# Moving the weighted sums of the second attention ahead of the keys' projection and of two transposes

**Profiler page.** How to read it: one execution, slowest core, us unless ns; L and a number is a source line. 1 busy time by engine, 2 the same in 40 slices (tenths; PEclk the granted TensorE clock), 3 DMA queues, 4 the chain that set the end, 5 groups by cost and what they waited for, 6 DMA issues and landing times. The chain is left out here.

```text
span 2707.1 us, 49260 instructions
## 1 busy us (share of the span) xinstructions
PE 2369.6 (88%) x15548; PEld 1781.3 (66%) x15548; DVE 1493.9 (55%) x3596; ACT 1353.2 (50%) x3222; POOL 1263.7 (47%) x1320
## 2 busy tenths in 40 slices
PE   7799996895899999399999999999979966999993
PEld 4333333663899999266666666667667846999993
DVE  6677773773455555266565665656525643555551
ACT  3577774221455555256565655566602113555551
POOL 1000000576477888433333333333305673888885
PEclk9799998997899999699999999999989987999996
DMA  3334441333687887421111111111145435777875
GB/s 102 123 122 133 128 136 60 117 139 127 170 175 167 177 172 167 87 77 53 44 56 47 50 57 44 54 54 47 57 144 184 147 126 149 168 166 179 174 167 101
DMA packets 239794, 314.48 MB, mean 116 GB/s; under 512 B 26006, under 2 KB 197610, under 8 KB 239496
## 3 DMA queue, kind: packets, MB, share of 16 engines
q1 hardware_dynamic: 173256, 206.70, 24.3%
q0 software_dynamic: 64000, 103.31, 18.2%
q10 hardware_dynamic: 2368, 2.33, 0.3%
HBM read 138.23 MB, written 157.45 MB: 109 GB/s over the span
## 5 line engine op out<-in xcount | busy, mean ns | idle before, releaser
L1574 POOL TENSOR_SCALAR hb_pr<-hb_pr,hb_rec 128x128 f32<-128x128 f32 (+3 forms) x512 | 263.9, 532 | 424.2 <-DVE hb_rec L1766 424.1
L1717 ACT ACTIVATE hb_pr<-hb_p_s,hb_nmax 128x128 f32<-128x128 f32 (+3 forms) x512 | 265.4, 525 | 221.5 <-DVE hb_nmax L1762 221.5
L1422 POOL DMA_INDIRECT token_rows<-ea_y,ea_token x160 | 260.6, 1629 | 88.7 <-issue 51.9
L1422 POOL DMA_INDIRECT token_rows<-eb_y,eb_token x160 | 261.6, 1635 | 83.9 <-issue 48.2
L795 DVE TENSOR_REDUCE ha_nmax<-ha_p_s 128x1 f32<-128x512 f32 x256 | 174.9, 690 | 87.5 <-PE ha_p_s L661 86.6
L1762 DVE TENSOR_REDUCE hb_nmax<-hb_p_s 128x2 f32<-128x256 f32 (+3 forms) x256 | 204.4, 820 | 12.2 <-PE hb_p_s L1640 5.9
L1653 PE MATMUL hb_p_t<-k_ident,hb_pr 128*128 128x128 f32 x1280 | 178.8, 279 | 28.3 <-POOL hb_pr L1574 21.0
L195 POOL TENSOR_TENSOR ma_ln_rstd<-ma_ln_var,k_mhalf 128x4 f32<-128x4 f32 x8 | 8.3, 1042 | 409.3 <-DVE ma_ln_var L179 409.2
L1653 PEld LDWEIGHTS hb_p_t<-k_ident,hb_pr 128*128 128x128 f32 x1280 | 140.9, 141 | 70.4 <-issue 31.5
L736 ACT ACTIVATE ha_pt<-ha_p_t 128x512 f32<-128x512 f32 x256 | 146.3, 598 | 68.8 <-PE ha_p_t L677 67.0
L1665 PE MATMUL hb_p_o<-hb_pt,hb_v 128*64 128x512 f32 (+3 forms) x1024 | 154.1, 444 | 0.8 <-ACT hb_pt L1735 0.8
(11 more groups left out here) (397 smaller groups left out, 6492.5 us busy)
## 6 DMA issues: line engine op xcount, KB each, us to landing
ea_w<-in_L_ffn_w SPq DMA_DIRECT2D x96, 256.0 KB
eb_w<-in_L_ffn_w SPq DMA_DIRECT2D x96, 256.0 KB
expert_in<-ha_blank SPq DMA_DIRECT2D x32, 722.5 KB, 4.6
ea_xin<-expert_in SPq DMA_DIRECT2D x32, 722.5 KB
expert_in<-hb_blank POOLq DMA_DIRECT2D x32, 722.5 KB, 4.8
eb_xin<-expert_in SPq DMA_DIRECT2D x32, 722.5 KB
heads_b_out<-hb_o SPq DMA_DIRECT2D x64, 256.0 KB, 2.0
mb_oT<-heads_b_out SPq DMA_DIRECT2D x8, 2048.0 KB, 9.2
```

Source lines behind the costliest of these rows:

```text
L1422: eng.indirect_dma_start(T["xs"], bass.IndirectOffsetOnAxis(ap=token[x.p][:, i:i + 1], axis=0), y[x.p % 2][:, i, :], None, bounds_check=TO ...
L1574: ins = eng.tensor_scalar(pr[x.p % 2][:, h, part], pr[x.p % 2][:, h, part], rec[:, t, h:h + 1], 1.0, ALU.mult, ALU.mult)
L1717: ins = eng.activation(pr[x.p % 2][:, h, part], p_s[t % 2][:, h, 0:(t + 1) * P], ACT.Exp, bias=nmax[:, t, h:h + 1], accum_out=sums[:, t, h ...
```

**Old kernel.**

- Time, median of 3 runs: 2706.4 us (2705.98 to 2707.99)
- Profiled execution: 2708.71 us, span 2707.1 us
- TensorE matmul, whole span: 2369.6 us busy (88%)
- VectorE / ScalarE / GpSimd, whole span: 55% / 50% / 47%
- Second attention, results `o` copied out: 1173.2 to 1965.5 us, 64 of them
- TensorE matmul in 1200 to 1400 us: 193.28 of 200 us busy, granted clock 1.00

**Reference program.**

```python
q = jnp.einsum('BSE,EHK->BSHK', x, w_q)
k = jnp.einsum('BSE,EHK->BSHK', x, w_k)
v = jnp.einsum('BSE,EHK->BSHK', x, w_v)
logits = jnp.einsum('BSHK,BMHK->BSHM', q, k) / math.sqrt(64)
probs = jax.nn.softmax(logits + mask, axis=3)
out = jnp.einsum('BSHM,BMHK->BSHK', probs, v)
return jnp.einsum('BSHK,EHK->BSE', out, w_o)
```

**Patch.** On TensorE the weighted sums come right after the scores of tiles 2 and 3; the keys' projection and the transposes of tiles 0 and 1 follow them. On ScalarE the list is put in the same order: both exponentials, then the copy of the weighted sums, then the keys' copy, then the copies of the transposes. VectorE's and GpSimd's lists stay as they are, and every instruction keeps its size and its waits.

```diff
--- before.py
+++ after.py
@@ -1695,12 +1695,12 @@
                 if x := head(1):
                     scores(x, 2)
                     scores(x, 3)
+                if x := head(2):
+                    weighted(x)
                 if x := head(0):
                     keys(x)
                 if x := head(1):
                     turned(x, (0, 1), 0)
-                if x := head(2):
-                    weighted(x)
                 if (y := item(1)) and u % TURN == 1:
                     residual_turned(y, head(1))
                 if x := ahead:
@@ -1736,18 +1736,19 @@
                                    ACT.Copy).then_inc(turned_act, 1)
                 if x := head(1):
                     exponentials(x, 2)
+                if x := head(1):
+                    exponentials(x, 3)
+                if x := head(2):
+                    eng.wait_ge(o_psum, x.n + 1)
+                    wait(eng, o_stored[x.p % 2], (x.turn * (R // 2) + x.p // 2) * 16)
+                    eng.activation(o[x.p % 2][:], p_o[:], ACT.Copy).then_inc(o_copied, 1)
                 if x := head(0):
                     eng.wait_ge(k_psum, x.n + 1)
                     eng.activation(ks[x.p % 2][0][:], p_j[:], ACT.Copy).then_inc(k_high, 1)
                 if x := head(1):
-                    exponentials(x, 3)
                     eng.wait_ge(t_psum, x.n * 3 + 1)
                     eng.activation(pt[x.p % 2][:, 0, 0, 0:2 * P], p_t[:, 0, 0:2 * P], ACT.Copy)
                     eng.activation(pt[x.p % 2][:, 0, 1, P:2 * P], p_t[:, 0, 2 * P:3 * P], ACT.Copy).then_inc(turned_act, 1)
-                if x := head(2):
-                    eng.wait_ge(o_psum, x.n + 1)
-                    wait(eng, o_stored[x.p % 2], (x.turn * (R // 2) + x.p // 2) * 16)
-                    eng.activation(o[x.p % 2][:], p_o[:], ACT.Copy).then_inc(o_copied, 1)
                 if (y := item(1)) and u % TURN == 1:
                     i, at = height(y)
                     eng.wait_ge(ht_psum, unit(y) + 1)
```

**Outcome.** The edit cost 2.0% of the run time.

The changed kernel takes 2762.07 us (median of 4 runs, 2756.05 to 2766.26) against 2707.19 us (4 runs, 2705.98 to 2710.81): ratio 1.0198, 95% interval 1.0182 to 1.0215, so 49 to 58 us slower. The profiled execution took 2760.88 us, with a span of 2759.3 us.

What follows compares the result with a forecast made beforehand. The prediction took TensorE to set the pace; 28 + 22 + 19 us of new waits less 25 us of stall gave about 44 us more, so 2750 us, 2736 to 2760 in 8 of 10 cases.

Steps and rivals of the forecast that it cites:

- main cause: Ordinary slots: values wait for the keys' readout, covered only by 0.75 us of transposes; about 0.87 us each, 28 us in 32.
- TensorE sets the pace: Ordinary slots of this stage: TensorE's work follows without a gap, so whatever makes it wait is paid in full.
- the transposes' stall for GpSimd's scaling of the softmax goes: Layernorm slots: transposes of tiles 0 and 1 no longer wait, about 1.5 us in each of 16; 21 to 25 us saved.
- The values wait there too: Layernorm slots: ScalarE reaches the keys late, so an estimated 1.2 us of wait each, 19 us in 16 slots.
- The residual's transposes: Slots after a layernorm: they also wait for VectorE's copies of tiles 0 and 1; about 1.4 us, 22 us in 16 slots.
- the rest has slack: Everything outside the ordinary, layernorm and after-layernorm slots was claimed to have slack; no time was added for it.
- The strongest way to the other side: Keys' readout covered after all by earlier copies, only the stall's 21 us go: about 2686 us; faster had chance 0.05.

Runs made afterwards that it cites:

- run 13: Not a label: part of "run 13 times", said of the unchanged kernel before, which went from 2700.51 to 2712.8 us beside the experiments.

**Why the time was missed though the mechanism held.**

The forecast was 2750 us, 2736 to 2760 in 8 of 10 cases; measured were 2762 us. The direction and the main cause held, the sum left things out.

**The main cause.** In the changed order only 0.75 us of transposes lie between the keys' projection and that of the values, which writes the same PSUM buffer, where 3.05 us of transposes and weighted sums lay before. The readout of the keys, a ScalarE copy and then a VectorE subtraction, ends 3.01 us after the keys start in both kernels. TensorE now stands and waits for it: 39.7 us in 46 slots. A slot is one step of the pipeline, in which a pair of heads comes in; ordinary ones hold neither a layernorm nor the transposes of its result. Run with the same order but the values in another buffer, the ordinary slot fell from 12.99 back to 12.20 us (12.17 before) and the time to 2731 us; with the keys' projection alone put back ahead of the sums, the time was 2700 us, 62 us below the changed kernel. The Trainium skill's page "PSUM — Partial Sum Buffer", section "Specifications (TRN2)", gives 8 banks of 512 fp32 values per partition; by their shapes this kernel's PSUM tiles fill all of them, so the experiment borrowed the weighted sums' bank and added none; no run here shows that limit itself.

**TensorE sets the pace, so each wait is paid in full:** right. Ordinary slots grew by 0.82 us, with 0.87 forecast; over 32 slots this is 26.2 us (28 forecast).

**In the slots with a layernorm the transposes' stall for GpSimd's scaling of the softmax goes:** right, 19.7 us in 13 slots became nothing. The values wait there too, as forecast, 1.15 us in most of these slots with 1.2 estimated, so a slot kept little of it, 13.89 to 13.39 us: 6.6 us less in 13 slots. The forecast had a net gain of 6 (19 us of new wait against 25 us of stall), and that it came so near is luck: both terms were counted for 16 slots, and the 25 us are more than the 21.0 us that the profile before shows for this stall in all.

**The residual's transposes (of a layernorm's result, in the slot after it) wait for VectorE's copies of tiles 0 and 1:** right in size per slot, 1.41 us with 1.4 forecast, but it was counted for 16 slots; the steady part of the pipeline has 13, so 18.3 us and not 22.

These three together give 37.9 us (44 forecast), that is 2744 us, less than was measured. **The step that failed is "the rest has slack", with the sum made of three kinds of slots alone.** Two pieces lay outside it, and the forecast had no term for either:

- The two slots where the loop jumps back grew from 14.84 and 14.60 to 18.07 and 18.11 us, 6.7 us in all. TensorE's gaps there are together no longer than before (2.28 us against 2.63 at the first jump), but the granted clock behind them was 0.66 over 10 us, where it had stayed at 1.00. A second trace of the changed kernel had 16.59 and 18.21 us; with the keys' projection put back the two slots took 14.54 and 14.69 us.
- The end of the stage, where no values are projected any more and the last pairs run out, took 4.4 us more in both traces. Of this 3.3 us are waits, 7.6 against 4.3, among them 1.5 us of the next scores for the same readout of the keys.

With these the change costs 49 us in the first trace, which on the 2706 us before would be 2755 us and inside the range; that too many slots were counted had hidden part of what was left out.

**The rest is spread between runs, which the range left too little room for.** In the first trace the stage also started 5.5 us late; in a second trace of the same kernel it started at the same time as before the change, and that execution took 2754.91 us. The kernel before, run 13 times beside the experiments, went from 2700.51 to 2712.8 us. How much of the median of 2762 us is such a late start can't be said, since one of its four executions was traced.

**The strongest way to the other side,** that the readout would be covered and only the stall's 21 us would go, didn't come about: nothing began earlier than the counted chain allowed.

**What to carry to other kernels.**

Where one PSUM buffer serves several products in turn, the work put between two of them is cover for the readout of the first: count the readout from the rows (here 3.01 us from the product's start) and keep that much other work behind it. Moving a long piece ahead to hide one stall can bare another; here the useful half of the change was to move the transposes alone behind the weighted sums (2700 us against 2706, a gain of 2 to 9 us by its interval), and the costly half was to take the keys along. In a loop's sum, count the slots at the jump and in the drain by themselves, and the steady ones by their true number.

**What the runs showed of the hardware that was not expected.**

Where the loop jumps back, TensorE has a gap that the profile puts down to issue, and its length depends on the order of the work. At the first jump it was 1.06 us in the kernel before, with a second gap of 1.57 us, waiting for ScalarE, some 3 us later; in the changed kernel it was a single gap of 2.28 us. The changed kernel's rows there:

```profile
1462.95 0.48 PE L1635 MATMUL hb_p_s<-hb_k_hi,hb_q_hi 64*128 64x128 f32 x2 [2.28 <-issue]
...
1467.05 1.05 PE L1605 MATMUL hb_p_j<-hb_ht_lo,w_q_hi 128*128 128x512 f32 x2
...
1471.71 2.38 PE L1665 MATMUL hb_p_o<-hb_pt,hb_v 128*64 128x512 f32 x16
```

From 1463 to 1469 us the granted clock was 0.50, the 1.2 GHz level, and the pair of matmuls that takes 0.62 us elsewhere took 1.05 us; from 1469.4 us on it was 0.99. The slot took 5.1 us more than an ordinary one, against 2.4 to 2.7 us before, when the clock stayed at 1.00. In the kernel with the values in another buffer the clock fell behind a gap of 2.17 us and not behind one of 1.97 us; with the keys put back, the gaps were 1.04 and 1.34 us at the first jump and 1.10 and 1.44 us at the second, and the clock held. The traces say something on why the gap is longer in one order than in the other. At each of the ten jumps that were traced, a packet of 16 KB runs on the instruction queue q8, and TensorE starts again 1.6 to 1.8 us after that packet has ended. In the changed kernel, where the values wait for the keys' readout, the packet starts 1.13 to 1.16 us after the values at all four jumps; in the kernel before and with the keys put back, where the values don't wait, it starts between 0.28 us ahead of them and 0.24 us behind. So the wait ahead of the values seems to delay this fetch, and with it the restart. With the values in another buffer the packet came 1.21 and 0.34 us after them, without such a wait, so other things move it too; no run was made to test it.

The clock at the start of the stage differs between executions with the same instructions up to there: as a mean over 1140 to 1150 us it was 1.00 before the change, 0.50 in the first trace after it and 0.57 in the second. The Trainium skill's page "TensorE: Matmul & The Clock Gate", section "What's actually happening", says that the gate passes either 1.2 or 2.4 GHz by how busy the engine has been, and that its monitor isn't tied to the kernel's start, so that the same kernel may change level at different points; these three traces agree.
